# First attention's denominators on GpSimd and TensorE, a held GpSimd, and no dummy matmuls at the last product

## The chip, the cores and the metric

The kernel runs on one core of one Trainium2 chip. The metric is the device time of one launch in microseconds. The engines are TensorE (PE in the profile, its weight loads PEld), VectorE (DVE), ScalarE (ACT), GpSimd (POOL) and SyncE (SP, which issues most of the DMAs).

## What is computed

A two-layer Perceiver on 64 latent rows of 128 numbers, with a context of 6272 rows of 128. Cut to what matters here:

```python
x = x + L0_xattn(ctx, ctx, layernorm(x), ...)   # 1 head, 64 queries on 6272 keys: the first attention
x = x + L0_attn(layernorm(x), ...)              # 8 heads, 64 x 64; values summed over groups of 8
x = x + L0_ffn(layernorm(x), ...)               # attention with RoPE, then 8 experts, top 2
x = x + L1_xattn(layernorm(x), ctx, ctx, ...)   # 16 heads, 64 queries on 6272 keys: most of the time
x = x + L1_attn(layernorm(x), ...)              # linear attention
x = x + L1_ffn(layernorm(x), ...)               # 8 experts, top 2, a layernorm of each, weighted sum

# the first attention, for one head:
p   = exp(scores / sqrt(128) + shift)           # [6272 keys, 64 queries]
out = (p.T @ ctx) / p.sum(over keys)            # numerator and denominator
```

## The kernel before

Every engine has its own hand-written stream of instructions. Semaphores order them: `step`/`after` name the main points of VectorE and TensorE, `sig` names all other counters, and `own` makes an engine wait for its own last instruction. An instruction waits only for what its stream says, and each engine runs its stream in order.

The context comes in as 49 tiles of 128 rows, in six chunks of eight tiles and one last tile (`CHUNKS` is 6). ScalarE rounds each chunk to 16 bits (`ctx_hi`, signal `chunk_hi`), and GpSimd subtracts to get the remainder (`ctx_lo`, line 879, signal `chunk_lo`). TensorE transposes the chunks, and coarse scores give an upper bound for the softmax: VectorE takes maxima (line 491), their maximum `max1` (line 496), TensorE turns it into a row, and VectorE makes the shift of 64 numbers from it (lines 498 and 499, step `shift1`). TensorE adds the shift to the scores of chunks 0 to 3 (line 1241), then computes and shifts those of chunks 4 to 6.

For each chunk b, ScalarE writes exp(scores) twice, as a 16-bit `P_hi` (line 978) and as a float32 `p1` (line 979). VectorE writes the low half `P_lo = p1 - P_hi` (line 507) and adds `p1` of the chunk before into `acc` (lines 510 and 512). TensorE's `weighted1(b)` multiplies chunk b with both halves, 24 matmuls of 64 columns (lines 1273 to 1275), and waits for `P_lo` of that chunk. At the end VectorE folds `acc` from 512 to 128 columns (lines 513 and 514, step `acc1`), TensorE sums it over partitions with a column of ones (lines 1288 and 1289, step `den1`), VectorE copies the numerator (`UT`), reduces a bias row for the next attention (`bvg`, line 518), takes the reciprocal and writes the residual `x1` (line 522). Its moments (`mv1`), four small constant instructions (lines 527 to 530) and the normalised `xn` (step `xn2`) follow. On TensorE, `y1` is followed by the matmul of `bvg` and by seven dummy matmuls (`busy(7, 5)`) before the transposition of `xn` (line 1319). `busy(n, b)` issues n matmuls of 512 columns into bank b whose results nobody reads.

In the last product (from line 1732) four experts' outputs are normalised on VectorE, scaled by ScalarE's fourfold `wf6` (line 1151; the last one by VectorE, line 860) and summed by TensorE (line 1746) behind two dummies, with three more in front of the fourth expert. VectorE adds the residual (line 862, `x6`) and SyncE stores it.

## Time and profile before

| | us |
|---|---|
| median of three runs | 263.2 |
| lowest and highest | 261.05, 263.68 |
| the profiled execution | 261.4 |
| its span | 259.6 |
| busy: TensorE, VectorE, ScalarE, GpSimd | 248.1, 192.8, 166.3, 130.0 |

The span is what the profiler records from the first to the last instruction of the core; the profiled execution's own time is 1.8 us longer. Busy times are sums over the whole span, and the second large attention holds most of them. For the change two short stretches count, so the timelines of those say more than the totals.

### The profile page before, as it was taken

To read this page: it belongs to the slowest core of one execution; us is meant where nothing else is said; L and a number is where in the kernel's file an instruction comes from. 1 tells how busy PE (TensorE), PEld (TensorE's weight loads), DVE (VectorE), ACT (ScalarE), POOL (GpSimd) and SP (SyncE) were. 2 spreads that over 40 slices of the span, in tenths; PEclk is the share of its full clock that TensorE was granted. 3 is DMA by queue.
4 is the path that set the end of the run, shared out by engine and by line. 5 is a ranking of instruction groups with operands and counts; after the bars stand their busy time and mean duration, and the time that the engine had idled before them with its cause. 6 is when DMAs were issued, how large, how long until landed. Compare 5 with 4: busy or idle time off the path is not lost.

```text
span 259.6 us, 7719 instructions
## 1 busy us (share of the span) xinstructions
PE 248.1 (96%) x3299; PEld 205.2 (79%) x3299; DVE 192.8 (74%) x438; ACT 166.3 (64%) x327; POOL 130.0 (50%) x82
## 2 busy tenths in 40 slices
PE   7998699999899999999999999999999999999996
PEld 6766545556577999998999998999999999994383
DVE  4797955646489888889878899878888964564663
ACT  4796624465766666656657777756665757784472
POOL 0388000110108586665786997866666866750020
PEclk9999979999899999999999999999999999999999
DMA  6997058000000000000000000000000000000000
GB/s 192 407 344 282 4 166 270 14 0 3 0 0 4 3 0 3 3 3 3 0 3 5 3 3 0 4 3 3 3 0 3 4 3 3 3 0 3 1 3 5
DMA packets 4380, 11.34 MB, mean 44 GB/s; under 512 B 933, under 2 KB 1589, under 8 KB 4090
## 3 DMA queue, kind: packets, MB, share of 16 engines
q1 hardware_dynamic: 4056, 10.58, 11.9%
q8 instruction: 26, 0.43, 0.7%
q10 hardware_dynamic: 290, 0.27, 0.4%
q14 instruction: 8, 0.07, 0.1%
HBM read 10.82 MB, written 0.03 MB: 42 GB/s over the span
## 4 chain that ended last, share of the span: by engine, by line
PE 78%; DVE 14%; ACT 4%; issue 1%; DMA 1%; DVEq 0%; ACTq 0%
PE bank L1160 9%; PE bank L1510 8%; PE bank L1555 8%; PE bank L1512 8%; PE bank L1511 8%; PE bank L1540 8%; PE bank L1542 8%; PE bank L1471 7%; DVE ctxT_lo L471 2%; PE bank L1576 2%; PE bank L1732 1%; DVE cm L491 1%; DVE cm L653 1%; DMA x<-in_x 1%; DVE acc L512 1%
## 5 line engine op out<-in xcount | busy, mean ns | idle before, releaser
L910 POOL TENSOR_TENSOR prob<-prob 128x1024 f16<-128x1024 f32 (+1 forms) x50 | 102.0, 2043 | 41.0 <-ACT prob L1072 40.9
L1070 ACT ACTIVATE prob<-bank 128x512 f16<-128x512 f32 (+1 forms) x100 | 59.2, 592 | 50.7 <-DVE bank L687 47.5
L687 DVE TENSOR_TENSOR bank<-bank,shift 128x512 f32<-128x512 f32 x94 | 65.0, 699 | 25.6 <-PE bank L1512 24.5
L1510 PE MATMUL bank<-qk_hi,ctxT_hi 128*128 128x128 f16 x388 | 69.9, 220 | 0.1
L1512 PE MATMUL bank<-qk_hi,ctxT_lo 128*128 128x128 f16 x388 | 69.9, 220 | 0.0
L1511 PE MATMUL bank<-qk_lo,ctxT_hi 128*128 128x128 f16 x388 | 69.9, 219 | 0.0
L653 DVE TENSOR_REDUCE cm<-bank 128x1 f32<-128x512 f32 (+1 forms) x96 | 58.6, 648 | 3.4 <-PE bank L1471 3.3
L1072 ACT ACTIVATE prob<-bank 128x512 f32<-128x512 f32 (+1 forms) x100 | 59.5, 595 | 0.0
L1540 PE MATMUL bank<-ctx_hi,prob 128*128 128x129 f16 x392 | 49.7, 220 | 0.0
L1542 PE MATMUL bank<-ctx_lo,prob 128*128 128x128 f16 x392 | 49.6, 219 | 0.0
L1542 PEld LDWEIGHTS bank<-ctx_lo,prob 128*128 128x128 f16 x392 | 38.4, 98 | 4.6
L1511 PEld LDWEIGHTS bank<-qk_lo,ctxT_hi 128*128 128x128 f16 x388 | 37.9, 98 | 4.5
L1510 PEld LDWEIGHTS bank<-qk_hi,ctxT_hi 128*128 128x128 f16 x388 | 37.9, 98 | 0.8 <-issue 0.5
L1540 PEld LDWEIGHTS bank<-ctx_hi,prob 128*128 128x128 f16 x392 | 38.4, 98 | 0.2
L1512 PEld LDWEIGHTS bank<-qk_hi,ctxT_lo 128*128 128x128 f16 x388 | 37.9, 98 | 0.0
L1471 PE MATMUL bank<-ctxT_hi,qk_hi 128*128 128x512 f16 (+1 forms) x96 | 35.5, 373 | 1.3 <-ACT qk_hi L1054 0.8
L1555 PE MATMUL bank<-ctx_hi,prob 128*128 128x129 f16 x392 | 31.4, 220 | 0.1
L1555 PEld LDWEIGHTS bank<-ctx_hi,prob 128*128 128x128 f16 x392 | 24.9, 98 | 0.6 <-DVE prob L701 0.3
L1160 PE MATMUL bank<-ctxT_hi,ident 128*128 128x512 f16 x68 | 21.4, 404 | 0.0
L943 ACT ACTIVATE roots<-mv,eps 64x1 f32<-64x1 f32 x8 | 2.4, 295 | 15.8 <-DVE mv L429 15.8
L1471 PEld LDWEIGHTS bank<-ctxT_hi,qk_hi 128*128 128x128 f16 x96 | 9.5, 100 | 2.7 <-DVE cm L653 1.5
L886 POOL TENSOR_TENSOR xfb<-xf,wide 64x128 f32<-64x128 f32 x1 | 0.5, 478 | 22.2 <-DVE xf L570 22.2
(397 smaller groups left out, 375.0 us busy)
## 6 DMA issues: line engine op xcount, KB each, us to landing
w<-in_ctx SPq DMA_DIRECT2D x4, 512.0 KB, 7.6
w<-in_w SPq DMA_DIRECT2D x2, 1024.0 KB
ctx<-in_ctx SPq DMA_DIRECT2D x2, 256.0 KB, 4.7
ctx<-in_ctx SPq DMA_DIRECT2D x1, 512.0 KB, 5.6
wv<-in_L_attn_Wv SPq DMA_DIRECT2D x1, 512.0 KB, 10.1
w<-in_w SPq DMA_DIRECT2D x2, 256.0 KB, 2.7
ew<-in_ew SPq DMA_DIRECT2D x1, 512.0 KB
w<-in_wq4n SPq DMA_DIRECT2D x1, 512.0 KB, 10.6
```

Of the source, the lines that this page charges most:

```text
L653: v.reduce_max(dst, bank[6 + n % 2][:, 0:width], AX).then_inc(sig("strip_max"), 1)
L687: v.tensor_tensor(o, o, over(shift4[:, g % 4, :], 4), ALU.add).then_inc(sig("shifted4"), 1)
L910: g.tensor_tensor(pl4[:, s, 0:width], P[:, s, 0:width], ph4[:, s, 0:width], ALU.subtract).then_inc(sig("prob4_lo"), 1)
L1070: a.activation(ph4[:, s, at], bank[2 * s + j][:, 0:width], ACT.Exp, scale=SOFT).then_inc(sig("prob4_hi"), 1)
L1072: a.activation(P[:, s, at], bank[2 * s + j][:, 0:width], ACT.Exp, scale=SOFT).then_inc(sig("prob4"), 1)
L1471: mm(bank[6 + n % 2][:, 0:w], qk_hi[:, GROUP * g:GROUP * g + GROUP], ctxT[:, 512 * i:512 * i + w], start=True, stop=True).then_inc(sig("st ...
L1510: mm(o, ctxT_hi[:, tile, :], qk_hi[:, at], start=(i == 0), stop=False)
L1511: mm(o, ctxT_hi[:, tile, :], qk_lo[:, at], start=False, stop=False)
L1512: ins = mm(o, ctxT_lo[:, tile, :], qk_hi[:, at], start=False, stop=(n > 0 and i == len(tiles) - 1))
L1540: mm(o[:, 0:D + 1], ph4[:, s, a:a + 128], ctx_hi1[:, tile, 0:D + 1], start=(kind == "block" and b == 0 and (g % 2 == 0 or g == GROUPS - 1) ...
L1542: ins = mm(o[:, 0:D], ph4[:, s, a:a + 128], ctx_lo[:, tile, :], start=False, stop=False)
L1555: ins = mm(sums4(p, t)[:, 0:D + 1], pl4[:, s, a:a + 128], ctx_hi1[:, tile, 0:D + 1], start=False, stop=(kind == "rest" and (i == len(todo) ...
```

## The change

- GpSimd sums the bias row for the next attention in three steps behind chunk 0 (`bv_sums`, signal `bvg`), in place of VectorE's reduction at line 518.
- GpSimd's `ctx_lo` of chunk 4 waits for `shift1`. The last tile's subtraction moves to VectorE, between `max1` and the shift (signal `last_chunk_lo`; TensorE and SyncE wait for it too).
- Behind its chunks GpSimd adds `p1` of chunks 0 to 3 into `acc` (three additions, `SUMMED` is 4). VectorE no longer adds chunks; it folds `acc` down to 64 columns.
- The denominators of chunks 4, 5 and 6 come from TensorE: `summed1` multiplies `P_hi` and `P_lo` with the column of ones of `ctx_hi1`, 16 matmuls of one column for chunk 4 behind its product and 18 for chunks 5 and 6 behind all products. One float32 matmul then adds `acc`.
- The four small VectorE instructions from behind `mv1` go between the low halves of chunks 0 to 3.
- The two groups of dummies in the last product (two and three) are left out.

```diff
--- before.py
+++ after.py
@@ -239,6 +239,7 @@
 
         wvg = sb("wvg", [128, D])
         bvg = sb("bvg", [1, D])
+        bv_sums = acc[0:1, 1, 0:512]
         xd2 = sb("xd2", [128, 2, 64])
         bqh = sb("bqh", [128, 4])
         Q2 = sb("Q2", [128, 2, 64])
@@ -352,6 +353,7 @@
         SCORES1 = (1, 6, 3, 5, 0, 2, 4)
         HI_AFTER = ((0,), (), (1,), (2,), (), (3,), (4, 5, 6))
         FILL = 6
+        SUMMED = 4
 
         def over(ap, n):
 
@@ -396,7 +398,8 @@
             load(wp4t[:], "wp4t", "w4_loaded")
             sp.wait_ge(*after("y1"))
             sp.wait_ge(sig("chunk_half_transposed"), 2 * CHUNKS + 1)
-            sp.wait_ge(sig("chunk_lo"), CHUNKS + 1)
+            sp.wait_ge(sig("chunk_lo"), CHUNKS)
+            sp.wait_ge(sig("last_chunk_lo"), 1)
             load(w5[:], "w5", "w5_loaded")
             load(gate6[:], "L1_ffn_gate_w", "w6_loaded")
             load(w16[:], "w16", "w6_loaded")
@@ -494,6 +497,9 @@
                 ins.then_inc(sig("max1_part"), 1)
             dve.wait_ge(sig("max1_part"), CHUNKS + 1)
             v.reduce_max(m1[:], cm1[:], AX).then_inc(step("max1"), 1)
+            dve.wait_ge(sig("chunk_hi"), CHUNKS + 1)
+            v.tensor_tensor(ctx_lo[:, TILES - 1, :], chunk[CHUNKS][:, 0, :], ctx_hi[:, TILES - 1, :],
+                            ALU.subtract).then_inc(sig("last_chunk_lo"), 1)
             dve.wait_ge(*after("max1_row"))
             own(v.reduce_max(mrow1[:], bank[7][0:1, 0:128].rearrange("p (h q) -> p q h", h=2), AX))
             v.tensor_scalar(shift1[0:1, :], mrow1[:], -1.0 / UP, HEADROOM * ROOT, ALU.mult, ALU.add).then_inc(
@@ -501,21 +507,26 @@
 
             dve.wait_ge(sig("w2_loaded"), 32)
             v.reduce_sum(wvg[:], wv2[:].rearrange("p (e j) -> p e j", j=8), AX).then_inc(sig("wvg"), 1)
+            dve.wait_ge(sig("const_loaded"), 16)
             for b in range(CHUNKS + 1):
                 n = 512 if b < CHUNKS else 64
                 dve.wait_ge(sig("prob1"), b + 1)
                 v.tensor_tensor(P_lo[:, b, 0:n], p1[:, b, 0:n], P_hi[:, b, 0:n], ALU.subtract).then_inc(
                     sig("prob1_lo"), 1)
-                if b == 2:
-                    own(v.tensor_tensor(acc[:, 0, 0:512], p1[:, 0, :], p1[:, 1, :], ALU.add))
-                elif b > 2:
-                    own(v.tensor_tensor(acc[:, 0, 0:512], acc[:, 0, 0:512], p1[:, b - 1, :], ALU.add))
-            own(v.tensor_tensor(acc[:, 0, 0:256], acc[:, 0, 0:256], acc[:, 0, 256:512], ALU.add))
-            v.tensor_tensor(acc[:, 0, 0:128], acc[:, 0, 0:128], acc[:, 0, 128:256], ALU.add).then_inc(step("acc1"), 1)
+                if b == 0:
+                    v.tensor_scalar(bqh[:, 0:2], k("half"), col("L0_attn_bq"), None, ALU.mult).then_inc(sig("bqh"), 1)
+                elif b == 1:
+                    v.tensor_scalar(bqh[:, 2:4], k("half"), col("in_bq"), None, ALU.mult).then_inc(sig("bqh"), 1)
+                elif b == 2:
+                    own(v.tensor_copy(V2[:, :, 16], k("pair2")))
+                elif b == 3:
+                    own(v.tensor_copy(V3[:, :, 8], k("pair3")))
+            dve.wait_ge(sig("sum1"), SUMMED - 1)
+            for w in (256, 128):
+                own(v.tensor_tensor(acc[:, 0, 0:w], acc[:, 0, 0:w], acc[:, 0, w:2 * w], ALU.add))
+            v.tensor_tensor(acc[:, 0, 0:64], acc[:, 0, 0:64], acc[:, 0, 64:128], ALU.add).then_inc(step("acc1"), 1)
             dve.wait_ge(*after("u1"))
             v.tensor_copy(UT[:], bank[7][:, 0:64]).then_inc(step("UT"), 1)
-            dve.wait_ge(sig("rows_loaded"), 16)
-            v.reduce_sum(bvg[:], row("L0_attn_bv").rearrange("p (e j) -> p e j", j=8), AX).then_inc(sig("wvg"), 1)
             dve.wait_ge(*after("den1"))
             own(v.reciprocal(rden1[:], bank[1][0:64, 0:1]))
             dve.wait_ge(*after("y1"))
@@ -523,11 +534,6 @@
 
 
             moments(x1[:], 1, "mv1")
-            dve.wait_ge(sig("const_loaded"), 16)
-            v.tensor_scalar(bqh[:, 0:2], k("half"), col("L0_attn_bq"), None, ALU.mult).then_inc(sig("bqh"), 1)
-            v.tensor_scalar(bqh[:, 2:4], k("half"), col("in_bq"), None, ALU.mult).then_inc(sig("bqh"), 1)
-            own(v.tensor_copy(V2[:, :, 16], k("pair2")))
-            own(v.tensor_copy(V3[:, :, 8], k("pair3")))
             dve.wait_ge(sig("root1"), 1)
             own(v.reciprocal(tiny[:, 7:8], roots[:, 1:2]))
             normed(xn[:], x1[:], 1, tiny[:, 7:8], "xn2")
@@ -873,11 +879,26 @@
                 ins.then_inc(sig("pool_own"), 1)
                 pool.wait_ge(sig("pool_own"), count[0])
 
-            for c in range(CHUNKS + 1):
-                n = CHUNK if c < CHUNKS else 1
+            bv = row("L0_attn_bv").rearrange("p (e j) -> p e j", j=8)
+            half_sums = bv_sums[:].rearrange("p (e j) -> p e j", j=4)
+            for c in range(CHUNKS):
                 pool.wait_ge(sig("chunk_hi"), c + 1)
-                g.tensor_tensor(ctx_lo[:, CHUNK * c:CHUNK * c + n, :], chunk[c][:, 0:n, :],
-                                ctx_hi[:, CHUNK * c:CHUNK * c + n, :], ALU.subtract).then_inc(sig("chunk_lo"), 1)
+                if c == 4:
+                    pool.wait_ge(*after("shift1"))
+                g.tensor_tensor(ctx_lo[:, CHUNK * c:CHUNK * c + CHUNK, :], chunk[c][:, 0:CHUNK, :],
+                                ctx_hi[:, CHUNK * c:CHUNK * c + CHUNK, :], ALU.subtract).then_inc(sig("chunk_lo"), 1)
+                if c == 0:
+                    pool.wait_ge(sig("rows_loaded"), 16)
+                    own(g.tensor_tensor(half_sums, bv[:, :, 0:4], bv[:, :, 4:8], ALU.add))
+                    own(g.tensor_tensor(half_sums[:, :, 0:2], half_sums[:, :, 0:2], half_sums[:, :, 2:4], ALU.add))
+                    g.tensor_tensor(bvg[:], half_sums[:, :, 0], half_sums[:, :, 1], ALU.add).then_inc(sig("bvg"), 1)
+
+            for b in range(1, SUMMED):
+                pool.wait_ge(sig("prob1"), b + 1)
+                if b > 1:
+                    pool.wait_ge(sig("sum1"), b - 1)
+                g.tensor_tensor(acc[:, 0, 0:512], acc[:, 0, 0:512] if b > 1 else p1[:, 0, :], p1[:, b, :],
+                                ALU.add).then_inc(sig("sum1"), 1)
 
             pool.wait_ge(sig("w3_loaded"), 80)
             pool.wait_ge(*after("xf"))
@@ -1266,7 +1287,10 @@
                 n = CHUNK if b < CHUNKS else 1
                 pe.wait_ge(sig("prob1_hi"), b + 1)
                 pe.wait_ge(sig("prob1_lo"), b + 1)
-                pe.wait_ge(sig("chunk_lo"), b + 1)
+                if b < CHUNKS:
+                    pe.wait_ge(sig("chunk_lo"), b + 1)
+                else:
+                    pe.wait_ge(sig("last_chunk_lo"), 1)
                 for j in range(n):
                     tile = CHUNK * b + j
                     at = slice(64 * j, 64 * j + 64)
@@ -1280,14 +1304,25 @@
             for b in range(4, CHUNKS + 1):
                 scores1(b)
                 shifted1(b)
+            den1 = bank[1][0:64, 0:1]
+
+            def summed1(b):
+
+                for j in range(CHUNK if b < CHUNKS else 1):
+                    at = slice(64 * j, 64 * j + 64)
+                    mm(den1, P_hi[:, b, at], ctx_hi1[:, 0, D:D + 1], start=(b == SUMMED and j == 0), stop=False)
+                    mm(den1, P_lo[:, b, at], ctx_hi1[:, 0, D:D + 1], start=False, stop=False)
+
             for b in range(CHUNKS + 1):
                 ins = weighted1(b)
+                if b == SUMMED:
+                    pe.wait_ge(sig("ones_column"), 1)
+                    summed1(b)
             ins.then_inc(step("u1"), 1)
+            for b in range(SUMMED + 1, CHUNKS + 1):
+                summed1(b)
             pe.wait_ge(*after("acc1"))
-            for j in range(2):
-                mm(bank[1][0:64, 0:1], acc[:, 0, 64 * j:64 * j + 64], ones[:, 0:1], start=(j == 0), stop=False)
-            mm(bank[1][0:64, 0:1], p1[:, CHUNKS, 0:64], ones[:, 0:1], start=False, stop=True).then_inc(
-                step("den1"), 1)
+            mm(den1, acc[:, 0, 0:64], ones[:, 0:1], start=False, stop=True).then_inc(step("den1"), 1)
             busy(1, 3)
             pe.wait_ge(*after("UT"))
             one(bank[0][0:64, 0:128], UT[:], b0[:]).then_inc(step("y1"), 1)
@@ -1312,7 +1347,8 @@
 
 
             pe.wait_ge(sig("w2_loaded"), 32)
-            pe.wait_ge(sig("wvg"), 2)
+            pe.wait_ge(sig("wvg"), 1)
+            pe.wait_ge(sig("bvg"), 1)
             mm(bank[3][:, 0:128], ones[0:1, :], bvg[:], start=True, stop=False)
             busy(7, 5)
             pe.wait_ge(*after("xn2"))
@@ -1735,13 +1771,11 @@
             pe.wait_ge(sig("wb6"), 1)
             for e in range(4):
                 mm(bank[4][0:64, 0:128], k("fold"), wb6[:, e, :], start=(e == 0), stop=False)
-            busy(2, 6)
             for e in range(4):
                 pe.wait_ge(sig("o6b"), e + 1)
                 if e < 3:
                     pe.wait_ge(sig("wf6"), e + 1)
                 else:
-                    busy(3, 6)
                     pe.wait_ge(sig("wf6_last"), 1)
                 ins = mm(bank[4][0:64, 0:128], wf6[:, e, :], o6b[:, e, :], start=False, stop=(e == 3))
             ins.then_inc(step("out6_ps"), 1)
```

## Rows read from the trace of the kernel before

**Rows 1.** The chain of waits, 20 to 60 us: start us, us, what
```profile
34.56 2.83 PE bank L1160 x7
```
**Rows 2.** Timeline of VectorE: start, us, engine, line, operation, shapes, count [idle before]
```profile
21.28 0.95 DVE L499 TENSOR_SCALAR shift<-mrow 1x64 f16<-1x64 f32 x1
22.16 1.20 DVE L503 TENSOR_REDUCE wvg<-wv 128x128 f32<-128x1024 f32 x1
23.83 1.75 DVE L507 TENSOR_TENSOR prob<-big,prob 128x512 f16<-128x512 f32 x2 [0.47 <-ACT big L979]
...
28.45 0.69 DVE L507 TENSOR_TENSOR prob<-big,prob 128x512 f16<-128x512 f32 x1
...
31.10 0.22 DVE L507 TENSOR_TENSOR prob<-big,prob 128x64 f16<-128x64 f32 x1
...
32.42 0.29 DVE L514 TENSOR_TENSOR acc<-acc 128x128 f32<-128x128 f32 x1
...
32.77 1.20 DVE L518 TENSOR_REDUCE bvg<-rows 1x128 f32<-1x1024 f32 x1
...
34.08 0.34 DVE L522 SCALAR_TENSOR_TENSOR x<-bank,rden,xb 64x128 f32<-64x128 f32 x1
...
35.71 0.34 DVE L433 TENSOR_SCALAR xn<-x,mv,tiny 64x128 f32<-64x128 f32 x1
```
**Rows 3.** The timeline of ScalarE, the same columns
```profile
23.21 0.59 ACT L979 ACTIVATE big<-bank 128x512 f32<-128x512 f32 x1
...
28.57 0.37 ACT L979 ACTIVATE big<-bank 128x64 f32<-128x64 f32 x1
```
**Rows 4.** TensorE by stretches: us, busy (count), granted clock, DMA share, GB/s
```profile
30.50:31.00 0.50, 0.43 (x15) 1.00 0.11 33
...
35.00:35.50 0.50, 0.50 (x3) 0.50 0.72 86
```
**Rows 5.** The timeline of TensorE
```profile
32.77 0.39 PE L1288 MATMUL bank<-ones,acc 128*64 128x1 f32 x4 [1.09 <-DVE acc L514]
...
34.50 2.90 PE L1160 MATMUL bank<-ctxT_hi,ident 128*128 128x512 f16 x7
37.33 0.36 PE L1319 MATMUL bank<-const,xn 64*128 64x64 f32 x1
```
**Rows 6.** The timeline of GpSimd, 8.5 to 27 us
```profile
13.12 2.06 POOL L879 TENSOR_TENSOR ctx_lo<-ctx,ctx_hi 128x1024 f16<-128x1024 f32 x1 [1.49 <-ACT ctx_hi L958]
...
18.10 6.93 POOL L879 TENSOR_TENSOR ctx_lo<-w,ctx_hi 128x1024 f16<-128x1024 f32 x4 [0.90 <-ACT ctx_hi L958]
```
**Rows 7.** Lines 507, 879, 660 (ns min/median/max); then timelines of VectorE, GpSimd
```profile
L507 DVE TENSOR_TENSOR prob<-big,prob x7: 224/693/908, 23.8 to 31.1; 128x512 f16<-128x512 f32 x6, 128x64 f16<-128x64 f32 x1
...
L879 POOL TENSOR_TENSOR ctx_lo<-w,ctx_hi x5: 878/2052/2067, 15.1 to 24.2; 128x1024 f16<-128x1024 f32 x4, 128x128 f16<-128x128 f32 x1
...
L660 DVE TENSOR_SCALAR shiftcols<-m x7: 226/227/1056, 92.5 to 211.4; 128x128 f16<-128x128 f32 x7
...
153.51 1.06 DVE L660 TENSOR_SCALAR shiftcols<-m 128x128 f16<-128x128 f32 x1
...
153.82 0.66 POOL L922 TENSOR_TENSOR acc<-w,acc 128x256 f16<-128x256 f32 x1
```
**Rows 8.** GpSimd by line and shape: count, busy us, mean ns, idle
```profile
L932 POOL TENSOR_TENSOR w<-lnb,w 128x512 f32<-128x512 f32 x1 | 1.0, 1041 | 1.1 <-DVE w L844 1.1
...
L898 POOL TENSOR_TENSOR qk_lo<-acc,qk_hi 128x128 f16<-128x128 f32 x1 | 0.4, 428 | 3.1 <-ACT acc L1055 3.1
```
**Rows 9.** The timeline of all engines, the end
```profile
254.70 0.35 ACT L1151 ACTIVATE w<-w,ve 128x64 f32<-128x64 f32 x1 [0.22 <-DVE ve L856]
...
255.08 0.87 PE L1746 MATMUL bank<-w 128*64 128x128 f32 x6
...
255.89 0.82 PE L1160 MATMUL bank<-ctxT_hi,ident 128*128 128x512 f16 x3
...
257.11 0.28 DVE L862 TENSOR_TENSOR x<-bank,x 64x128 f32<-64x128 f32 x1 [2.14 <-PE bank L1746]
```

## The prediction

> **What bounds the kernel now.** I read the chain of waits first: TensorE carries most of the program, and the change touches two places of it, the end of the first attention (about 21 to 38 us) and the last product (254 to 257 us). In the first place the chain goes through VectorE's additions and then through seven dummy matmuls, 2.83 us [rows 1]. VectorE's own rows show the rest: the shift at 21.28, the first low half `P_lo` at 23.83, low halves and additions in turn, the last low half at 31.10, the last fold at 32.42, `bvg` at 32.77, the residual `x1` at 34.08, `xn` at 35.71 [rows 2]. The low halves of chunks 4 and 6 start at 28.45 and 31.10: 1.33 us per chunk, a low half and an addition. ScalarE needs less, since its seventh copy starts 5.36 us after its first, 0.9 us each [rows 3]. So VectorE paces the stretch, and TensorE waits: 15 matmuls fit in 0.43 us, 0.029 us each, so a chunk's 24 take 0.7 of those 1.33 us [rows 4], and ahead of the denominator it sits idle for 1.09 us [rows 5]. The granted clock is 0.50 at 35.00 [rows 4]. The transposition of `xn` starts at 37.33, though `xn` was there at 36.05: the dummies hold it [rows 2, 5].
>
> **The shift.** It takes 0.95 us on 64 numbers of one partition [rows 2]. GpSimd's `ctx_lo` chunks 3, 4, 5 and the last tile run from 18.10, at 2.03 us each, so chunk 4 ends at about 22.2, together with the shift (22.23) [rows 6]. Of seven shift columns (line 660) six took 227 ns and one 1056, and at that one's time, 153.51, GpSimd was at work [rows 7]. So the instruction waits for GpSimd. With chunk 4 held until after it, it should take 0.15 to 0.25 us and end at about 21.47. TensorE is at its scores until about 21.6, so the shift matmuls start then and no longer 0.06 us behind 22.23, at 22.29: **0.7 us earlier**. ScalarE's first copy is complete at 23.1 instead of 23.80 [rows 3].
>
> **GpSimd.** After the shift it has chunk 4 and chunk 5 (2.03 us each) and three additions of 512 numbers; a product of that shape took 1.04 us [rows 8]. In all 7.2 us, from 21.55. The bias sums in front (512, 256 and 128 numbers: 1.04, some 0.7, 0.43 and own waits, 2.4 us, [rows 8]) go into its gaps of 1.49 us ahead of chunk 1 and 0.90 us ahead of chunk 3 [rows 6], so they cost nothing. The cover is just enough; what runs over would push chunk 3 under the shift, at the worst the whole 0.7 us back. VectorE's new subtraction of the last tile (as long as a fold of 128 numbers, 0.29 us [rows 2]) lies where VectorE waits for the row of maxima, and costs 0.3 us if it does not.
>
> **Can both work at once?** This decides. A low half reads two tensors of SBUF. The first one, under GpSimd's chunk 5, took 908 ns against a median of 693, and GpSimd's last tile, right behind, took 878 ns where the same shape takes 428 [rows 7, 8]. So each waited for the other: VectorE 0.22 us until chunk 5 was over (24.2), GpSimd 0.45 us until the low half was over. I put the two in one line, not side by side. The Trainium skill (SBUF — State Buffer, "Who interferes with whom") has it in general: a VectorE instruction with two SBUF inputs and a GpSimd one that reads SBUF block each other for a whole instruction. By side-by-side work the sum would be that of the second rival below; by the page it is the one worked out here.
>
> Hence, with 0.62 us of hold for a low half and 1.02 for a sum: chunk 4 from 21.55 to 23.58; low half 0 to 24.2; chunk 5 to 26.23; low half 1 to 26.85; sum 1 to 27.87; low half 2 to 28.49; sum 2 to 29.51; low half 3 to 30.13; sum 3 to 31.15; low halves 4 and 5 to 31.77 and 32.39; the short one to 32.55. It ends at 31.32 now, so **1.2 us later**, although VectorE has five additions less: three of them, and the 1.4 us by which chunks 4 and 5 are held, come back through the line. The folds of 256, 128 and 64 numbers (0.42, 0.29 and 0.22, from the row of 128, with waits 1.0) end at 33.6, where they end at 32.71 now [rows 2].
>
> **TensorE's new sums.** 16 matmuls of one column stand behind chunk 4's product and 18 behind the last. No row has this shape. The nearest is the 0.029 us of a matmul of 64 columns [rows 4]; I bound them by 0.015 and 0.06 (0.3 or 1.1 us for the 18) and take 0.029: 0.46 and 0.52 us. From low half 4 at 31.8: its product 0.7, its sum 0.46, product 5 to 33.75, product 6, the sums, and the last denominator matmul starts at 34.4. Now it starts at 32.77 as three float32 matmuls of two passes, the first two of them 0.39 us [rows 5]; from there to `x1` are 1.31 us, of which two matmuls less save 0.3. So `x1` starts at 35.4 and not 34.08: **1.3 us later**. `bvg` moved away saves nothing here, since `y1` ends just ahead of 34.08 as well; the four small instructions moved from behind `mv1` bring `xn` 0.2 us nearer to `x1`.
>
> **The dummies behind.** `x1` to transposition is 3.25 us now, at the 1.2 GHz level: the seven take 2.90 us [rows 5]. Three at the program's end, at 2.4 GHz, take 0.82 [rows 9], so seven at 2.4 GHz take under 1.9, and by halving 2.90 some 1.5. Then `xn`'s own way binds, 1.97 us less 0.2. What TensorE did before the clock fell was thin, idle time and then one-column matmuls. In the changed kernel it works from 31.8 to 35.2 with hardly a gap, so I take the clock as kept: transposition at 35.4 + 1.85 = 37.25, **0.1 us earlier**, and the microsecond behind it, which ran partly at 0.50, saves 0.3. The first place in all: 0.4 us faster. SP's loads wait for `y1` and so start a microsecond later; they fill weights of later stages, and the stretch itself reads none of them.
>
> **The end.** Two dummies stand ahead of the products at 255.08 and three behind the first three experts, at 255.89; `x6` starts at 257.11. Without them experts 0 and 1 run at once, expert 2 waits for ScalarE's last scaling, over at 255.05, and the remaining four passes take 0.65 us (six took 0.87): `x6` at 255.8 [rows 9]. **1.3 us saved** (1.1 to 1.4); behind it come only `x6` and the store, so all of it counts.
>
> **Sum.** 0.4 + 1.3 = 1.7 us. The profiled execution took 261.4 us (span 259.6, 1.8 around it): 259.7 on its own scale. It lies 1.8 below the runs' median of 263.2; on that, 261.5.
>
> **The rivals.** About 1% is what a measurement here can tell from no change; the three runs alone spread over 2.6 us.
>
> *The small instructions wait too.* The two `bqh` scalings and two copies now stand between low halves and are of the shift's kind. The one of 1056 ns even let a second GpSimd instruction, at 153.82, go first [rows 7]. Then sum 1 gets ahead of `bqh`, and low half 1 ends at 28.0, not 26.85; GpSimd is through at 30.1, the low halves and copies follow, the last at 33.2: 0.6 us more, 262.1. The Trainium skill, same section, counts copies and tensor_scalar among those that can block. Against it: 2 to 16 numbers are soon over.
>
> *Side by side.* If 24.2 was chance, low halves follow ScalarE from 23.1 (the last at 28.85), GpSimd ends at 29.0, the denominator at 30.2, and `x1` starts at 31.2: 2.9 us earlier. With the dummies at 2.4 GHz 1.4 more, 0.3 behind them, 1.3 at the end: 5.9 us, 257.3. For it: line 503's reduction took 1.20 us under GpSimd, and the one at 32.77 as long without it [rows 2]. Against it: a reduction has one input, and the rows of 878 and 908 ns.
>
> *The clock falls before the dummies all the same.* Then they bind, 3.1 us behind `x1`, at 38.5: 1.15 later than now, less 1.3: 263.1.
>
> *Slower, by the starved stretch.* Between 24.4 and 31.8 TensorE gets 0.7 us of work per 1.65 to 2.4 us, thinner than the 0.7 per 1.33 at which it kept its clock. If the clock falls there and stays low into the last chunks, the 2.6 us from 31.8 to the denominator nearly double: 2.3 later, with the small instructions 2.9. Less 1.7: 263.8 to 264.4. It decides (costs more than 1.7) if about three quarters of those 2.6 us run at 1.2 GHz.
>
> **Chances.** Forecast 0.36 (own range 260.7 to 262.3), small instructions 0.13, side by side 0.22, clock at the dummies 0.17, slower 0.12. The range is 258.0, which leaves out most of the side-by-side case, to 264.4. Faster by over 1% (below 260.6): side by side, and parts of the forecast where the line is shorter than worked out, 0.31. Slower by over 1% (above 265.8): the last case with all its bounds, 0.07. The rest 0.62.
>
> **What would show it.** The shift at 0.15 to 0.25 us; low halves of 1 to 2 us and GpSimd sums of 1.6 us where they meet (side by side: 0.69 and 1.04); the last low half's end at 32.5; `x1` at 35.4; a granted clock of 1.00 at the seven dummies and the transposition at 37.2; `x6` 0.75 us behind the last scaling. The forecast is wrong if `x1` comes ahead of 33, or if the clock is 0.50 before 32.

## The result and the profile after

| | before | after |
|---|---|---|
| median of six runs each | 263.03 us | 268.09 us |
| lowest and highest | 259.85, 263.68 | 264.55, 270.52 |
| ratio after / before | | 1.018, 95% interval 1.0125 to 1.0232 |
| the profiled execution, its span | 261.4, 259.6 | 270.52, 268.7 |

Every ratio here and below is taken over the fast executions of each kernel alone (within 1.5% of its fastest), so it is not the quotient of the medians beside it.

The changed kernel is 1.8% slower, outside the predicted range of 258.0 to 264.4. The forecast of 261.5 missed by 6.6 us, and the two rivals that cost most came together, at more than their price.

The first view is from the page of the changed kernel, its busy times and the row of the granted clock (tenths of full speed, each digit a fortieth of the span).

```profile
PE 256.8 (96%) x3324; PEld 213.0 (79%) x3324; DVE 193.3 (72%) x434; ACT 166.4 (62%) x327; POOL 137.0 (51%) x87
...
PEclk9999756998688999999999999999999999999999
```

VectorE did no less work in total (193.3 us against 192.8), since the additions it lost came back as waits. TensorE's busy time rose by 8.7 us with hardly more work: it ran slower. The dips are at digits 5 to 7 (27 to 47 us) and 10 to 13 (60 to 87 us). The next view has TensorE by stretches of 2 us in the changed kernel: busy time (matmuls), granted clock, DMA share, GB/s.

```profile
28.00:30.00 2.00, 0.86 (x24) 1.00 0.01 4
30.00:32.00 2.00, 1.29 (x24) 0.70 0.00 0
32.00:34.00 2.00, 1.44 (x24) 0.50 0.00 0
...
42.00:44.00 2.00, 2.00 (x6) 0.50 0.89 244
44.00:46.00 2.00, 2.00 (x12) 0.89 0.95 377
```

From 28 to 30 us TensorE had one chunk's 24 matmuls, 0.86 us of work in 2. The 0.70 says that 60% of the next 2 us were at the lower level of 1.2 GHz, so the clock fell at 30.8; by the last row it came back at 44.4. That is 13.6 us. The kernel before had 3.4 there, from 34.8 on, worked out in the same way from its rows by 4 us:

```profile
32.00:36.00 4.00, 3.08 (x16) 0.85 0.19 50
36.00:40.00 4.00, 3.99 (x18) 0.72 0.91 330
```

At the lower clock a chunk's 24 matmuls take 1.44 us. The cause of the thin stretch is on VectorE:

```profile
23.26 0.18 DVE L505 TENSOR_SCALAR shift<-mrow 1x64 f16<-1x64 f32 x1
...
25.16 1.04 DVE L514 TENSOR_TENSOR prob<-big,prob 128x512 f16<-128x512 f32 x1 [0.59 <-ACT big L1000]
26.12 2.02 DVE L517 TENSOR_SCALAR bqh<-const,cols 128x2 f32<-128x2 f32 x1
28.06 0.68 DVE L514 TENSOR_TENSOR prob<-big,prob 128x512 f16<-128x512 f32 x1
28.66 1.23 DVE L519 TENSOR_SCALAR bqh<-const,cols 128x2 f32<-128x2 f32 x1
29.81 0.68 DVE L514 TENSOR_TENSOR prob<-big,prob 128x512 f16<-128x512 f32 x1
30.41 1.24 DVE L521 COPY V<-const 128x8 f32<-128x8 f32 x1
31.68 0.69 DVE L514 TENSOR_TENSOR prob<-big,prob 128x512 f16<-128x512 f32 x1
32.29 1.25 DVE L523 COPY V<-const 128x16 f32<-128x16 f32 x1
33.58 1.43 DVE L514 TENSOR_TENSOR prob<-big,prob 128x512 f16<-128x512 f32 x3
...
40.85 0.34 DVE L533 SCALAR_TENSOR_TENSOR x<-bank,rden,xb 64x128 f32<-64x128 f32 x1 [1.08 <-PE bank L1181]
```

and GpSimd beside it:

```profile
23.59 4.53 POOL L888 TENSOR_TENSOR ctx_lo<-w,ctx_hi 128x1024 f16<-128x1024 f32 x2 [1.45 <-DVE shift L505]
28.08 1.78 POOL L900 TENSOR_TENSOR acc<-big 128x512 f32<-128x512 f32 x1
30.01 3.50 POOL L900 TENSOR_TENSOR acc<-acc,big 128x512 f32<-128x512 f32 x2
```

The two engines take turns. Low half 0 waits for GpSimd's chunk 4, and chunk 5 waits for low half 0 (4.53 us for the two chunks, where two others of them take 4.08). Then an instruction of two numbers per partition waits for the whole of chunk 5, 2.02 us. After that each GpSimd addition goes through while VectorE holds a small instruction (1.23 to 1.25 us), and each low half while GpSimd holds an addition (1.75 us in place of 1.04 [rows 8]). So the low halves come every 1.75 to 1.9 us, where VectorE alone gave one every 1.33.

On TensorE behind it, at 1.2 GHz:

```profile
39.22 0.35 PE L1325 MATMUL bank<-ones,acc 128*64 128x1 f32 x2
...
40.66 0.79 PE L1352 MATMUL bank<-bvg,ones 1*128 1x128 f32 x2
41.38 3.17 PE L1181 MATMUL bank<-ctxT_hi,ident 128*128 128x512 f16 x7
44.48 0.27 PE L1355 MATMUL bank<-const,xn 64*128 64x64 f32 x1
```

And the end of the program, as the timeline of all engines has it, answers to [rows 9]:

```profile
264.76 1.36 PE L1780 MATMUL bank<-w 128*64 128x128 f32 x8
...
265.01 0.35 ACT L1172 ACTIVATE w<-w,ve 128x64 f32<-128x64 f32 x1 [0.22 <-DVE ve L862]
...
266.16 0.28 DVE L868 TENSOR_TENSOR x<-bank,x 64x128 f32<-64x128 f32 x1 [0.88 <-PE bank L1780]
```

`x6` starts 0.80 us behind the last scaling (before: 2.06), so the tail gave 1.26 us.

**The ledger of the two profiled executions.** The spans differ by 9.1 us. The shift starts 1.98 us later (23.26 and 21.28), which is not the change: ScalarE rounds chunk 1 at 13.96 where it did at 11.99, and in another execution of the same kernel (e15, below) it is 11.99 again. The shift itself gives 0.77 back. From its end to the transposition it takes 21.04 us and not 15.10: 5.9 lost. From there to `x6` it takes 221.7 and not 219.8, although the tail is 1.26 shorter: 3.2 lost, with no changed instruction in between. There the clock was low for 10.3 us of the stretch from 63 to 83 us, and for 3.4 us in the kernel before. That part does not hang on the first place, as the traces of the experiments show: those of e2, e5, e6, e8 and e14 kept the clock through the first place, have the same trimmed tail, were low for 10.2 to 10.3 us in the same later stages, and take 220.8 to 221.6 us from the transposition to `x6`. The profiled execution of the kernel before was a lucky one, with 6.8 us at the lower clock in all where 62 others have 11.9 on average.

### The profile page after: what moved, and what is told of

Same layout as the page of the kernel before. It is cut to its first block, busy times and chain, and to the rows that moved or that the text cites. A ratio compares the mean times of both kernels' runs of the same rounds, so it can differ in the third digit from the quotient of the medians.

```text
span 268.7 us, 7773 instructions
## 1 busy us (share of the span) xinstructions
PE 256.8 (96%) x3324; PEld 213.0 (79%) x3324; DVE 193.3 (72%) x434; ACT 166.4 (62%) x327; POOL 137.0 (51%) x87
## 2 busy tenths in 40 slices
DMA packets 4380, 11.34 MB, mean 42 GB/s; under 512 B 933, under 2 KB 1589, under 8 KB 4090
## 3 DMA queue, kind: packets, MB, share of 16 engines
q1 hardware_dynamic: 4056, 10.58, 11.5%
## 4 chain that ended last, share of the span: by engine, by line
PE 80%; DVE 12%; ACT 5%; issue 2%; ACTq 0%; DVEq 0%
PE bank L1181 11%; PE bank L1546 8%; PE bank L1591 8%; PE bank L1548 8%; PE bank L1547 8%; PE bank L1576 8%; PE bank L1578 7%; PE bank L1507 7%; DVE ctxT_lo L474 2%; PE bank L1612 2%; DVE cm L494 1%; DVE cm L659 1%; ACT prob L999 1%; ACT big L1000 1%; PE bank L1198 1%
## 6 DMA issues: line engine op xcount, KB each, us to landing
ctx<-in_ctx SPq DMA_DIRECT2D x2, 256.0 KB, 4.7
w<-in_w SPq DMA_DIRECT2D x2, 256.0 KB, 2.7
```

## The experiments

Two theories stood. Theory B: the two engines exclude each other, which starves TensorE, and the clock does the rest. Theory A: the change's new work is simply longer on VectorE's and TensorE's line, clock or not. The times are medians, each with the ratio to the kernel before on the same chip; the experiments ran on three chips, on which the kernel before had 264.73 us (e1 to e4), 263.0 (e5 to e10) and 265.27 (e12 to e15), so medians of different groups are not to be set side by side. The events are counted from the shift's end, which takes the input's landing out.

**One quantity first, as every run shows it.** Each run has a span and a mean granted clock, and span x 2 x (1 - clock) is its time at 1.2 GHz. Over all 157 runs (62 of the kernel before, 95 of the changed kernel and the experiments), a fit with one constant per kernel and one slope says that a microsecond at 1.2 GHz costs 0.40 us, with 0.9 us left over per run. The constant is the kernel's span without any such time, good to some 0.3 us for nine or ten runs and 0.5 us for four to six.

| kernel | runs | at 1.2 GHz, mean us | constant, us |
|---|---|---|---|
| before | 62 | 11.9 | 257.9 |
| after, and the same again (e15) | 6, 4 | 20.5, 16.1 | 257.8, 258.6 |
| e1 small instructions back | 4 | 10.3 | 257.1 |
| e2 with dummies | 10 | 6.8 | 258.7 |
| e3 tail alone, on before | 10 | 11.4 | 256.9 |
| e4 hold alone, on before | 10 | 9.1 | 258.4 |
| e5 e1 and dummies | 10 | 9.7 | 257.8 |
| e6 e1, sums on VectorE | 10 | 6.6 | 256.0 |
| e8 no hold | 4 | 12.8 | 259.1 |
| e10 sums on VectorE, no hold, dummies | 4 | 6.8 | 257.9 |
| e12 before, thinned | 4 | 20.6 | 259.1 |
| e13 e12 and dummies | 10 | 11.8 | 260.0 |
| e14 all sums on TensorE | 9 | 14.2 | 257.7 |

After and before have the same constant within the fit's error, and 8.6 us more at 1.2 GHz cost 3.5 us. The median moved by 5.1 us; most of the rest is the choice of six runs of the kernel before, whose median of 263.0 is 1.5 us under that of the 62 later ones (264.5).

**e1: the four small instructions back behind `mv1`.**

```diff
-                if b == 0:
-                    v.tensor_scalar(bqh[:, 0:2], k("half"), col("L0_attn_bq"), None, ALU.mult).then_inc(sig("bqh"), 1)
...
             moments(x1[:], 1, "mv1")
+            v.tensor_scalar(bqh[:, 0:2], k("half"), col("L0_attn_bq"), None, ALU.mult).then_inc(sig("bqh"), 1)
...
```

> The changed kernel with the two bqh scalings and the two small copies put back behind mv1. Theory A (the small instructions hold the line of VectorE and GpSimd): the low halves follow each other closer, the last one ends 0.6 us or more sooner behind the shift (now 11.6 us behind it), and the kernel gains 0.6 to 1 us on the changed one, about 267. Theory B (what costs is TensorE's clock, which falls because TensorE gets too little work, and the small instructions are part of the starving): 1.65 us per chunk is still thin, the clock still falls at about 30 us and stays low for some 10 us; gain 0.6 to 1.5 us. If the clock does not fall, the gain is 4 us or more, 264 or less, and the small instructions alone were the cause.

Median 262.68 us in four runs, 259.17 to 267.71, ratio 0.984 (0.974 to 0.994). The last low half ends 11.00 us behind the shift and not 11.57. That is the 0.6 us of the small-instructions rival. The profiled execution of this kernel was its slowest (267.71), and it had the clock low for as long as the changed kernel did (23.9 us). So the step is worth 0.6 us of line. The median fell further than I expected, to the value that I had reserved for "the clock does not fall": the other three runs had 10.5 us or less at 1.2 GHz. Whether the small instructions, which make the spacing 1.75 to 1.9 us, also make the fall more frequent, four runs can't say.

**e2: dummies behind the first four products** (four, four, four and two).

```diff
                 ins = weighted1(b)
+                if b < 4:
+                    busy((4, 4, 4, 2)[b], 1)
```

> The changed kernel with dummy matmuls between the products of the first attention: 4, 4, 4 and 2 behind those of chunks 0 to 3, into a bank that nobody reads then. VectorE and GpSimd are untouched. Theory B (clock): the granted clock stays at 1.00 from 24 to 45 us, the last products take 0.7 us and not 1.4, the 34 one-column matmuls 0.029 us each and not 0.053, the seven dummies behind y1 1.5 us and not 3.1; 4 us less than the changed kernel, about 264. Theory A (the line of VectorE and GpSimd is the whole loss): no change, 268, or slower by the dummies.

263.18 us in ten runs, ratio 0.991 (0.986 to 0.996), from 1.018. Nothing is taken off the line: its last low half ends later than in the changed kernel (11.89). The clock stays up in the whole stretch, as its rows by 4 us say:

```profile
28.00:32.00 4.00, 4.00 (x83) 1.00 0.02 6
32.00:36.00 4.00, 3.96 (x92) 1.00 0.01 4
```

`x1` comes 15.18 us behind the shift (17.41), the transposition 17.02 (21.04): 4.0 us less, beside matmuls whose results nobody reads. This trace alone does not give the 4.0 us to the dummies: its scores had stopped for 2.13 us ("issue"), and e15 below kept its clock with a stop of 0.86 us and without dummies. The runs do: of the ten of e2 and the ten of e5 none had more than 13.8 us at 1.2 GHz, while seven of the changed kernel's ten had 17 or more, and e5's trace has no stop. What was lost in the first place is the clock, more than the line.

**e3: the tail's dummies left out of the kernel before, and nothing else.**

```diff
-            busy(2, 6)
...
-                    busy(3, 6)
```

> The kernel before without the five dummies of the last product, nothing else. Expected by the forecast: x6 starts 0.75 us behind ScalarE's last scaling and not 2.06, 1.3 us less, ratio to before 0.995. Rival: the dummies held the clock, without them the last products run at 1.2 GHz and the gain is under 0.5 us.

263.63 us, ratio 0.993 (0.987 to 0.9995). `x6` is again 0.80 us behind the last scaling, and the constant falls by 1.0:

```profile
257.95 0.35 ACT L1151 ACTIVATE w<-w,ve 128x64 f32<-128x64 f32 x1 [0.22 <-DVE ve L856]
...
259.10 0.28 DVE L862 TENSOR_TENSOR x<-bank,x 64x128 f32<-64x128 f32 x1 [0.88 <-PE bank L1744]
```

This step was right in size, and it stands by itself. The trace shows one thing more. Up to the last product this is the kernel before, to the instruction, and its clock fell at 33.4 us, 11.2 behind the shift, and came back at 43.7:

```profile
32.00:36.00 4.00, 2.91 (x14) 0.68 0.03 11
36.00:40.00 4.00, 4.00 (x13) 0.50 0.86 289
40.00:44.00 4.00, 4.00 (x15) 0.54 1.00 360
```

So the kernel before, too, can lose the clock in the first place for 10.2 us; what the change brings is an earlier fall (7.4 us behind the shift) and, by the runs, a more frequent one: 17 us or more at 1.2 GHz in seven of its ten, and in 11 of the 62 of the kernel before.

**e4: the hold alone, on the kernel before** (GpSimd's chunk 4 waits for `shift1`, the last tile goes to VectorE).

```diff
+                if c == 4:
+                    pool.wait_ge(*after("shift1"))
```

> The kernel before with GpSimd held at chunk 4 until the shift is out, and the last tile's subtraction on VectorE; all additions stay on VectorE, and bvg, the small instructions and all dummies stay where they were. Forecast's steps: the shift takes 0.15 to 0.25 us (0.7 us gained), but chunks 4 and 5 now stand between the first low halves: low half 1 at 26.9 in the time of before, last one at 32.8 instead of 31.32. If only the line counts: 1 us slower, ratio 1.004. If the thinner work also lets the clock fall before the last products (theory B): 2 to 4 us slower. Rival: the hold is what its words say, a gain of 0.7 us.

263.54 us, ratio 0.998 (0.994 to 1.002): nothing. The shift takes 0.18 us in place of 0.95, but the last low half ends 10.80 us behind it and not 9.09. Of these 1.7 us, 1.3 are ScalarE's first `P_hi`, which starts 1.82 us behind the shift and not 0.53 as in the changed kernel's trace, since TensorE stopped in its scores for 1.14 us with "issue" as the reason. That leaves 0.4 for the held chunks in the line, which no run shows without such a stop.

**e5: e1 and e2 together.**

> The changed kernel with both edits of the runs before: small instructions behind mv1 and 4, 4, 4, 2 dummies between the first products. If the two causes are separate (the line of VectorE and GpSimd, and TensorE's clock), both gains come: last low half 11.0 us behind the shift, no half clock before 50 us, x1 some 14.5 us behind the shift instead of 17.4, and 5 us less than the changed kernel. If they are one, this is no better than the kernel with dummies alone, by more than 0.3 us.

263.32 us, ratio 1.007 (1.002 to 1.013). In the trace the two add up: last low half 10.99, `x1` 14.29 (14.5 expected), all at 2.4 GHz. In the time it doesn't show: its runs have 9.7 us at 1.2 GHz, e2's 6.8, and in both profiled executions all of it lies in later stages. By the constants, which take that out, e5 is 0.9 us under e2 (257.8 and 258.7), twice the error. The expectation was met in the stretch; the two totals, from different chips, neither bear it out nor refute it.

**e6: e1, and the three additions on VectorE** behind the low halves, as before; chunks 4 to 6 stay on TensorE.

```diff
+                if b == 2:
+                    own(v.tensor_tensor(acc[:, 0, 0:512], p1[:, 0, :], p1[:, 1, :], ALU.add))
+                elif 2 < b <= SUMMED:
+                    own(v.tensor_tensor(acc[:, 0, 0:512], acc[:, 0, 0:512], p1[:, b - 1, :], ALU.add))
...
-                g.tensor_tensor(acc[:, 0, 0:512], acc[:, 0, 0:512] if b > 1 else p1[:, 0, :], p1[:, b, :],
-                                ALU.add).then_inc(sig("sum1"), 1)
```

> The changed kernel with the three additions of chunks 0 to 3 on VectorE instead of GpSimd, and the small instructions behind mv1 (so it differs from the run with these alone by the place of the additions only). GpSimd is still held, TensorE still sums chunks 4 to 6. Theory A (VectorE's low halves and GpSimd's work stand in one line): an addition costs 0.7 us on VectorE and 1.0 on GpSimd, so the last low half ends 1 us sooner than with the sums on GpSimd (11.0 us behind the shift), at 10.0; if both engines worked side by side, VectorE's additions would make it 2 us later, at 13.

261.01 us, ratio 0.988 (0.981 to 0.994): the best version, 1.2% faster than before by the ratio and 0.8% by the medians. Most of it can be the tail, which alone gave 0.993; by the constants the rest is worth 0.9 us (256.9 and 256.0), twice the error. The timeline of its VectorE:

```profile
21.14 0.18 DVE L505 TENSOR_SCALAR shift<-mrow 1x64 f16<-1x64 f32 x1
...
27.05 0.68 DVE L517 TENSOR_TENSOR acc<-big 128x512 f32<-128x512 f32 x1
27.77 0.69 DVE L514 TENSOR_TENSOR prob<-big,prob 128x512 f16<-128x512 f32 x1
28.37 0.69 DVE L519 TENSOR_TENSOR acc<-acc,big 128x512 f32<-128x512 f32 x1
...
33.82 0.34 DVE L528 SCALAR_TENSOR_TENSOR x<-bank,rden,xb 64x128 f32<-64x128 f32 x1 [0.61 <-PE bank L1173]
```

An addition costs VectorE 0.68 us; on GpSimd it holds VectorE for 1.02 to 1.08 (copies and a scaling of 1.23 to 1.25 us that take 0.16 to 0.21 alone). The last low half ends 9.93 us behind the shift (10.0 expected), `x1` starts at 12.50 and the transposition at 14.52. `x1` is 0.65 us further behind the shift than before, of which the shorter shift pays 0.77; the transposition is 0.6 us nearer, since the dummies run at the full clock. That is 1.00 throughout:

```profile
24.00:28.00 4.00, 2.48 (x80) 1.00 0.15 53
28.00:32.00 4.00, 3.16 (x96) 1.00 0.01 4
```

**e8: no hold, the rest of the change kept.**

```diff
-                if c == 4:
-                    pool.wait_ge(*after("shift1"))
```

> The changed kernel without the hold: GpSimd's chunk 4 does not wait for the shift. Theory A: the shift takes 0.95 us again (0.7 us lost), but chunk 4 is through before the low halves come, so low half 0 no longer waits and everything behind it comes 1.4 us sooner: last low half 10.2 us behind the shift instead of 11.6, some 0.7 to 1 us faster than the changed kernel. If the hold was worth what it says, 0.7 us slower than the changed kernel.

266.40 us in four runs, ratio 1.016 (1.003 to 1.029). I had expected more from it. The low halves do run earlier behind the shift (the last ends at 9.54), but the shift is later:

```profile
22.48 1.92 DVE L501 TENSOR_TENSOR ctx_lo<-w,ctx_hi 128x128 f16<-128x128 f32 x1
24.32 0.27 DVE L504 TENSOR_REDUCE mrow<-bank 1x64 f32<-1x128 f32 x1
24.63 1.73 DVE L505 TENSOR_SCALAR shift<-mrow 1x64 f16<-1x64 f32 x1
```

Two instructions on the path of the maxima now wait for a GpSimd chunk each: the last tile's subtraction, which the change brought there and which took 0.28 us with the hold, and the shift. So the hold serves the changed kernel more than the forecast had it, because the change itself put a second instruction with two inputs into that place: from `max1` to `x1` it is 16.80 us here and 16.12 in e15, which has the hold and, like this run, a kept clock. The times don't separate the two; none of the four runs here had more than 13.8 us at 1.2 GHz.

**e10: e1 and e6 without the hold, two dummies behind each of the first four products.**

> A kernel put together from the findings: TensorE's sums of chunks 4 to 6 kept, the three additions of chunks 0 to 3 on VectorE, GpSimd not held, small instructions behind mv1, bvg on GpSimd, no dummies at the end, and 2 dummies behind each of the first four products. Expected: shift 0.95 us, last low half 7.7 us behind its end (9.1 before, less two additions of 0.7), x1 at 10.5 instead of 11.85, no half clock before the transposition of xn; 3 to 4 us less than the kernel before. Rival: TensorE's 34 one-column matmuls and the thinner last stretch take it back, no gain over the kernel without end dummies.

262.65 us in four runs (258.68 to 265.86), too few for a ratio. The last low half ends 8.37 us behind the shift (7.7 expected), `x1` at 11.34, the shortest of all from the shift's end, but the shift takes 1.73 us and the subtraction 1.90, as in e8. One wait is traded for the other.

**e12: the kernel before, made thin.** One more reduction on VectorE for each of the first five chunks, into scores' maxima that nobody reads any more; GpSimd, TensorE's instructions and the dummies are untouched.

```diff
+                if b < 5:
+                    v.reduce_max(cm1[:, b:b + 1], p1[:, b, :], AX)
```

> The kernel before with one more VectorE reduction of a chunk's p1 (0.68 us, its result is not read again) behind the low halves of chunks 0 to 4, nothing else; GpSimd has no part in it. It makes the products come every 1.9 us or so instead of 1.33. Theory B (thin work on TensorE lowers the clock, whatever makes it thin): the granted clock falls to 0.50 near 30 us and stays there past the seven dummies; of the 3 us that VectorE's line is longer come 5 or more at the transposition of xn, and the mean time at the half clock is above that of before. Rival (the clock fell by something of the changed kernel's own, its one-column matmuls or GpSimd): half clock as before, 3 us slower.

269.15 us in four runs, ratio 1.013 (1.007 to 1.018). There is no addition on GpSimd in it, no small instruction between low halves and none of the change's 34 matmuls of one column, only a chunk every 1.92 us instead of 1.33. The rows of its TensorE:

```profile
28.00:32.00 4.00, 1.88 (x60) 1.00 0.01 2
32.00:36.00 4.00, 2.33 (x39) 0.61 0.01 4
36.00:40.00 4.00, 4.00 (x13) 0.50 0.40 85
40.00:44.00 4.00, 4.00 (x14) 0.50 0.88 326
```

The clock falls at 32.9, 10.4 us behind the shift, and its runs have 20.6 us at 1.2 GHz, as the changed kernel's (20.5); the kernel before has 13.3 on this chip. So spacing by itself raises the time at the lower clock, without any instruction of the change. The trace is weaker evidence than the runs: I had expected the fall near 30 us, it came only 0.8 us sooner behind the shift than in e3, and the transposition is 3.6 us later than before, for a line that is 2.5 longer, where I had expected 5 or more.

**e13: e12 with four dummies behind each of the first four products.**

```diff
                 ins = weighted1(b)
+                if b < 4:
+                    busy((4, 4, 4, 4)[b], 1)
```

> The same with four dummy matmuls behind each of the first four products. Theory B: the clock keeps 1.00 through the stretch, the transposition of xn comes 2 to 3 us sooner behind the shift than without dummies, and the whole is 2 us faster or more, although TensorE has 16 matmuls more. Rival: no difference.

266.33 us in ten runs, ratio 1.001 (0.996 to 1.005), from 1.013. VectorE's line is the same as in e12 to a hundredth (last low half 11.54 and 11.55). The time at 1.2 GHz fell from 20.6 to 11.8 us a run, and the median by 2.8 us, as expected. The other two expectations were missed: the transposition comes 18.47 us behind the shift, only 0.2 sooner than in e12, and the clock did not hold. In the profiled execution the clock fell later than in e12, at 36.6, behind the last chunks, which had no dummies of their own:

```profile
28.00:32.00 4.00, 4.00 (x81) 1.00 0.03 6
32.00:36.00 4.00, 2.45 (x54) 1.00 0.00 0
36.00:40.00 4.00, 3.67 (x15) 0.58 0.21 58
```

**e14: all seven denominators by one-column matmuls**, each chunk's behind its product, no `acc`, small instructions behind `mv1`.

```diff
-                if b == SUMMED:
+                if b == 0:
                     pe.wait_ge(sig("ones_column"), 1)
+                if b < 5:
                     summed1(b)
```

> The changed kernel with all denominators on TensorE (98 one-column matmuls, no additions and no folds on VectorE or GpSimd), small instructions behind mv1, the hold kept. Chunk 5 on GpSimd still keeps low half 1 until 26.9 in the time of before; then low halves follow every 0.62 to 0.7 us: last one about 8.5 us behind the shift. TensorE needs 1.2 us for a chunk (40 matmuls of 0.029 us), so its line ends at about 10.5, x1 11.5 us behind the shift: 1 us better than with VectorE's additions (12.5), about 258 to 260. Rival: the one-column matmuls are worth more than 0.029 us each or lower the clock: no gain over VectorE's additions.

263.83 us in nine runs, ratio 0.993 (0.988 to 0.997). VectorE has only the low halves, and the last ends 7.77 us behind the shift. But `x1` starts at 13.34, where I had expected 11.5:

```profile
22.98 6.06 DVE L514 TENSOR_TENSOR prob<-big,prob 128x512 f16<-128x512 f32 x7 [0.58 <-ACT big L985]
33.19 0.23 DVE L517 COPY UT<-bank 128x64 f32<-128x64 f32 x1 [4.15 <-PE bank L1284]
```

VectorE is idle for 4.15 us: TensorE is now the one that is behind, with a product of 0.7 us and a sum of 0.5 for each chunk and 4.00 us of work in the 4 from 28 to 32. The mixed version e6 is 0.84 us shorter. Three of the nine runs had 24 us at 1.2 GHz, though the profiled one had none in this stretch; no trace shows where.

**e15: the changed kernel once more, unchanged.**

> The changed kernel again, unaltered, beside the others on their chip. By the first measurement: 1.8% slower than before, with the clock at 0.50 from about 30 us on for more than 10 us, and twice the time at the half clock.

267.06 us, four runs: 262.88, 263.75, 270.37, 270.49. The first was profiled, and in it the clock stayed up through the first place:

```profile
24.00:28.00 4.00, 2.45 (x66) 1.00 0.26 101
28.00:32.00 4.00, 2.00 (x58) 1.00 0.01 2
32.00:36.00 4.00, 4.00 (x109) 1.00 0.02 4
```

The same instructions, nearly the same line (last low half 11.70 us behind the shift), and a span of 261.1 and not 268.7 us. TensorE's scores had stopped for 0.86 us ("issue"), so the thin stretch began 1.0 us later behind the shift. It was no less thin: by rows of 2 us TensorE had 2.85 us of work in the six from 26 on and kept its clock, where the changed kernel's first trace has 2.09 us in the four before 30 and fell at 30.8. Thin work makes the fall likely; it does not bring it every time. The time at 1.2 GHz in the ten runs of this kernel: 24.0 three times, 23.6 three times, 17.0, 10.5 twice, 6.8. This run is the changed kernel without its clock loss, and so the fairest measure of the other steps.

## Why the prediction was wrong, step by step

Microseconds from the shift's end, but for the first and the last two rows:

| | before | forecast | after | after, clock kept (e15) |
|---|---|---|---|---|
| the shift takes | 0.95 | 0.15 to 0.25 | 0.18 | 0.18 |
| end of the last low half | 9.09 | 11.1 | 11.57 | 11.70 |
| `x1` starts | 11.85 | 13.9 | 17.41 | 14.99 |
| transposition of `xn` | 15.10 | 15.8 | 21.04 | 16.83 |
| from there to `x6` | 219.8 | 218.2 | 221.7 | 220.2 |
| last scaling to `x6` | 2.06 | 0.75 | 0.80 | 0.80 |

- **The shift: right.** It waited for GpSimd, and with the hold it takes 0.18 us. That the gain reaches TensorE was half right: in e2, e4 and e15 TensorE's own scores stopped for 2.13, 1.14 and 0.86 us and the gain was gone there. That is not the hold's doing, as e3 and e10 without it have a stop of 0.87 us as well.
- **GpSimd and VectorE in one line: right.** The forecast put the last low half at 11.1 and e1, without the small instructions between, has 11.00. Side by side (the second rival) is out. GpSimd's additions took 1.75 to 1.78 us beside VectorE, where I had put some 1.6.
- **Small instructions: the first rival was right, my forecast wrong.** I let the rival stand at 0.13 because 2 to 16 numbers are soon over. They took 0.16 to 0.21 us behind `mv1` (e6) and 1.23 to 2.02 us here. What counts is not how long they run but that each one must wait its turn, and then lets GpSimd's next addition in. It cost 0.6 us, as the rival had it. The Trainium skill (SBUF — State Buffer, "Who interferes with whom") lists copies and tensor_scalar among those that can take the ports shared with GpSimd, where their operands allow it, and the trace agrees with 2.02 us for two numbers per partition.
- **The bias sums on GpSimd: right.** 1.26, 0.61 and 0.42 us for them, and chunk 3 still waited 0.49 us for ScalarE behind them, so they cost nothing.
- **One-column matmuls: right.** 0.033 us each at 2.4 GHz (18 from 34.82 to 35.38 in e15), forecast 0.029; at 1.2 GHz 0.053.
- **From the last low half to `x1`: 0.4 us short.** Forecast 2.85, measured 3.29 with the clock kept. The term that was too small is TensorE's, to the denominator: 2.23 us and not 1.85.
- **The tail: right,** 1.26 us saved of 1.3, and e3 shows it alone.
- **The step that failed: "so I take the clock as kept".** I looked at the full work from 31.8 to 35.2 and took it to be what decides the level at the dummies. The granted clock had fallen at 30.8, ahead of that work, after TensorE had had 0.86 us of work in two. The starved-stretch rival said this, and I gave it 0.12 and a price that was too low. Its own term was near: from the last low half to `x1` it is 5.84 us and not 3.29, 2.55 more where I had put 2.6 us to "nearly double". But I held the fall at the dummies for another case, and it is the same fall: the seven take 3.17 us and not 1.68, and the transposition is 1.8 us later still. Together 4.3 us, which with a last low half 0.1 us sooner are the 4.2 by which the two executions differ at the transposition. Two rivals with one cause should have been one rival, with their prices added.
- **What no case held: the stages behind.** Between transposition and `x6` the changed kernel lost 3.2 us on unchanged code, with 10.3 us at 1.2 GHz where there were 3.4. The traces do not lay this to the fall in the first place: e3 fell there for 10.2 us and had 3.4 us in the later stages, while e2, e4, e5, e6, e8 and e14 kept the clock there and had 10.2 to 10.3. What differs between executions of one kernel is enough to move a single trace by 1.4 us (221.68 and 220.24 for this stretch in the two of the changed kernel), and the sum had no term for it.

Without the clock, then, the change is worth about nothing: in e15 the first place is 1.73 us longer behind the shift, 0.77 of it paid by the shift, and the tail gives 1.26. Net 0.3 us faster, where the forecast had 1.7, and the constants of the fit, 257.9 and 257.8 to 258.6, likewise show no gain beyond their error. The small instructions are 0.6 of the missing 1.4 us and the way to `x1` 0.4. The 0.3 that I gave the microsecond behind the transposition can't be read in e15, since it had more time at 1.2 GHz in the later stages than the profiled execution of before (6.8 and 3.4 us). The rest of the result goes with the clock: the fall ahead of the dummies, in most executions of the changed kernel.

**What stays open.** Why the clock falls in one execution of this kernel and not in the next (seven of ten had 17 us or more at 1.2 GHz, three 10.5 or less) is shown only in part: e2, e12 and e13 show that thin work leads to it and that filling works against it, and the later start in e15 goes with a kept clock, but no run moved that start by itself. e1's runs without dummies had 10.3 us on average and e5's with them 9.7, so there the dummies show only in the one trace of each. Why the clock falls again between 56 and 82 us in every execution that was traced, for 3.4 to 10.3 us, was not tried. Nor was what TensorE's "issue" stops of 0.59 to 2.13 us in its scores are; they stand in the traces of e2, e3, e4, e8, e10 and e15, and not in those of before, after, e1, e5, e6, e12, e13 and e14.

## What to carry to other kernels

Before work goes to GpSimd, count what stands on VectorE beside it: an instruction with two inputs in SBUF, or a copy or scaling of a few numbers, waits for the whole of GpSimd's, so an addition that costs VectorE 0.68 us is cheaper there than one on GpSimd that holds it for one. When a change spaces TensorE's work out (here 0.7 us per 1.9 instead of per 1.33), price the lower clock from the first thin gap on and over everything that TensorE carries behind it (here 4.2 us up to the transposition), not only at the dummies or products that one looks at; a few dummies in the gaps are a cheap test of it. Before a loss in a stage that was not changed is laid to the change, look at other executions of both kernels. And where two rivals have one cause, add their prices.

## What the hardware showed that was not expected

- Half the clock costs less than half of the time: 0.40 us per microsecond at 1.2 GHz, over 157 runs. That other engines bind for part of it would explain this and was not tested. But the kernel before spends 12 us there and the changed one 20.5, so the lower level costs the changed one 8 us, 3% of its span. The Trainium skill (TensorE: Matmul & The Clock Gate, "Part 1: The HAM clock gate") puts the cost of the ramp up to the full clock below 1% of a typical kernel. In this kernel the clock went down again behind the start in every execution that was traced, and all of it together costs the measured 3%.
- One program on one chip had 262.9 and 270.5 us (e15). A median of four such runs says little; the time at 1.2 GHz beside each run says what the median hides.
- A `tensor_scalar` of 128 x 2 numbers took 2.02 us, ten times its 0.19; the instruction ahead of it on its own engine held it for 0.08 us of that.
